# A second delta spread over the first at 26 of the 112 places of a state space kernel

### What is the reference?

```python
def _ssm_layer(x, A_log, Dp, W_dbc, W_dt, b_dt):
    A = -jnp.exp(A_log)
    dbc = jnp.einsum('ble,ce->blc', x, W_dbc)
    delta, Bm, Cm = jnp.split(dbc, [DT_RANK, DT_RANK + N_STATE], axis=-1)
    delta = jax.nn.softplus(jnp.einsum('blr,er->ble', delta, W_dt) + b_dt)
    dA = jnp.exp(delta[..., None] * A)
    dBx = (delta * x)[..., None] * Bm[:, :, None, :]
    def combine(c1, c2):
        a1, h1 = c1
        a2, h2 = c2
        return (a1 * a2, h1 * a2 + h2)
    _, hs = jax.lax.associative_scan(combine, (dA, dBx), axis=1)
    y = jnp.einsum('blen,bln->ble', hs, Cm)
    return y + Dp * x
...
for i in range(NUM_LAYERS):
    x = _ssm_layer(x, A_log[i], D[i], W_dbc[i], W_dt[i], b_dt[i])
    if i < NUM_LAYERS - 1:
        b, l, d = x.shape
        x = x[:, :l // 2 * 2].reshape(b, l // 2, 2, d).mean(axis=2)
```

### What was edited?

At the places named in `TWICE`, the spread is issued two times into the same slot. The second writes the same values over the first, and only the second raises the semaphore on which ScalarE waits. Places are counted through the three layers: 0 to 63, 64 to 95 and 96 to 111.

```diff
+TWICE = tuple(range(15, 19)) + tuple(range(25, 28)) + tuple(range(55, 66)) + tuple(range(80, 84)) + (97, 98, 110, 111)
...
             since = steps_since(i, stage, s)
             if since is not None:
                 pe.wait_ge(scanned, before(i, stage, STEPS) + s - since + 1)
+            if sum(STEPS[:stage]) + s in TWICE:
+                spread(ps_d[:, d_slot(stage, s), :], stage, s)
             spread(ps_d[:, d_slot(stage, s), :], stage, s).then_inc(d_ready, 1)
```

### Where does the old version spend its time?

One profiled execution on the slowest core, in us unless ns is written; L12 is line 12 of the kernel. 1 busy time (PEld: TensorE's weight loads), 2 busy tenths in 40 slices (PEclk: granted clock), 3 DMA queues, 4 the chain that ended last, 5 costly groups with the idle time before them and its releaser, 6 DMA issues. The chain is left out here.

```text
span 8852.1 us, 128988 instructions
## 1 busy us (share of the span) xinstructions
PE 6455.6 (73%) x42757; PEld 2670.3 (30%) x43074; DVE 7238.2 (82%) x7066; ACT 5470.5 (62%) x11302; POOL 6176.4 (70%) x4103
## 2 busy tenths in 40 slices
PE   5677777777777677777777777777776588878888
PEld 1222222222222222222222222222222366653333
DVE  6788888888889889888898888889887577755555
ACT  3566666666667667666676666666665455543333
POOL 4788888888888888888888888888887433320000
PEclk7788887787888888878888888888887555558888
DMA  4778888888888888878888888878886444430000
GB/s 157 246 262 268 268 265 267 272 267 267 265 273 273 271 272 276 270 263 269 269 277 268 272 265 274 268 265 271 274 268 223 129 115 113 112 92 6 8 7 7
DMA packets 979194, 1937.74 MB, mean 219 GB/s; under 512 B 583752, under 2 KB 666701, under 8 KB 978621
## 3 DMA queue, kind: packets, MB, share of 16 engines
q1 hardware_dynamic: 978621, 1930.59, 67.2%
HBM read 1459.47 MB, written 438.45 MB: 214 GB/s over the span
## 5 line engine op out<-in xcount | busy, mean ns | idle before, releaser
L691 DVE TENSOR_TENSOR_SCAN h<-ps_d,b_x 128x750 f32<-128x750 f32 (+1 forms) x3584 | 5901.0, 1701 | 743.0 <-ACT ps_d L597 313.2
L597 ACT ACTIVATE ps_d<-ps_d,decay 128x750 f32<-128x750 f32 (+2 forms) x6144 | 3482.1, 621 | 1958.6 <-PE ps_d L822 1943.0
L728 POOL TENSOR_TENSOR b_x<-b_x,b_in 128x750 f32<-128x750 f32 x2048 | 3290.5, 1649 | 627.6 <-DMA b_x<-u_rows 443.2
L822 PE MATMUL ps_d<-stack,pick 128*128 128x238 bf16 (+6 forms) x9411 | 2000.7, 322 | 1408.6 <-DVE h L691 1314.3
L731 POOL TENSOR_TENSOR b_x<-b_x,b_in 128x750 f32<-128x750 f32 (+1 forms) x1536 | 2473.4, 1643 | 540.3 <-DMA b_x<-u_rows 538.5
L851 PE MATMUL ps_y<-h,c_out 128*32 128x256 f32 x21504 | 1967.9, 454 | 562.1 <-DVE h L691 332.8
L822 PEld LDWEIGHTS ps_d<-stack,pick 128*128 128x128 bf16 x9728 | 728.1, 104 | 2973.9 <-DVE h L691 2092.0
L615 ACT ACTIVATE y_sb<-ps_y 128x512 f32<-128x512 f32 (+1 forms) x1408 | 826.9, 587 | 207.6 <-PE ps_y L851 197.8
L851 PEld LDWEIGHTS ps_y<-h,c_out 128*32 128x32 f32 x21504 | 496.1, 118 | 1397.7 <-ACT y_sb L615 519.0
L1645 POOL TENSOR_TENSOR root_ffn<-root_ffn,power_ffn 125x3 f32<-125x3 f32 x32 | 27.2, 849 | 711.3 <-DVE root_ffn L994 711.3
L1608 DVE TENSOR_TENSOR weighted<-ps_m,active 128x375 f32<-128x375 f32 x512 | 257.5, 545 | 305.0 <-ACT active L1490 302.3
(11 more groups left out here) (159 smaller groups left out, 5592.0 us busy)
## 6 DMA issues: line engine op xcount, KB each, us to landing
b_x<-u_rows SPq DMA_DIRECT2D x1536, 750.0 KB, 5.7
y_scratch<-y_sb SPq DMA_DIRECT2D x384, 768.0 KB, 7.1
b_x<-u_rows SPq DMA_DIRECT2D x256, 748.0 KB, 6.2
spread<-rel_sc SPq DMA_DIRECT2D x128, 423.0 KB
y_scratch<-y_sb SPq DMA_DIRECT2D x128, 384.0 KB, 4.7
pos<-spread SPq DMA_DIRECT2D x128, 280.5 KB
stack<-part SPq DMA_DIRECT2D x96, 187.5 KB, 5.8
y_nat<-y_scratch SPq DMA_DIRECT2D x1024, 12.0 KB, 4.0
```

The costliest lines, as they stand in the source:

```text
L597: last = act.activation(d, d, ACT.Exp, scale=decay[:, stage, e:e + 1])
L691: dve.tensor_tensor_scan(h[:, g % 2, place * wide:(place + 1) * wide], ps_d[:, d_slot(stage, s), 0:wide], b_x[:, slot, half:half + wide], ...
L728: last = pool.tensor_tensor(b_u, b_u, b_in[0][:, 0:n], ALU.mult)
L822: last = pe.matmul(to[:, a:b], pick[:, r, :], stack[stage][:, q, a - j * n:b - j * n], start=True, stop=True)
```

### How long did it take before?

| | |
|---|---|
| time, median of 3 | 8854.97 us |
| time of the profiled execution | 8854.23 us |
| its span | 8852.1 us |
| TensorE matmul busy | 6455.6 us (73%) |
| VectorE busy | 7238.2 us (82%) |
| ScalarE busy | 5470.5 us (62%) |
| GpSimd busy | 6176.4 us (70%) |
| mean granted clock of TensorE | 0.784 |
| granted clock, 400 to 6800 us | 0.81 |
| scans, L691 | 3584 x 1701 ns, 743.0 us idle before them |

### What happened to the run time?

Change in run time: -0.35%.

The change took 8821.15 us (median of 10 executions), the kernel before 8852.27 us (10 executions): a ratio of 0.9965, 95% interval 0.9955 to 0.9975. That is 31 us less, or about 1 us for each of the 32 pairs. The profiled execution took 8831.32 us, with a span of 8829.2 us against 8852.1 us. Its mean granted clock was 0.808 (0.784 before). It was 10 us slower than the median of its kernel, so the traces show 23 us of the 31.

A forecast was written before the change was run, and what follows sets the result against it. VectorE's scans were taken to bound the state space stage. Saving 3.2 us of exponential waits an iteration, less 1.3 us given back, nets 1.9 us x 32 = 60 us: 8795 us predicted, between 8700 and 8880.

The forecast's parts named there:

- What set the pace: State space stage: VectorE's scans set the pace; the change can win only their waits for ScalarE's exponential, 9.6 us an iteration.
- That the clock can be held: Ahead of places where TensorE's clock falls: added activity keeps it high for part of them, saving 3.2 us an iteration.
- the gain from the waits: Scans' waits for the exponential: about a third of 9.6 us an iteration saved, 3.2 us; net 1.9 us.
- given back: Doubled spreads meeting a low clock, and earlier scans only reaching the DMA wait sooner: some 1.3 us an iteration lost.
- The price of a doubled spread: TensorE: 26 added spreads of 0.5 us at 2.4 GHz, 13 us an iteration, mostly disappearing in idle time at high clock.
- Which places: Late spreads come where TensorE's clock has fallen; scans waited 1.81 us before one place and 1.25 us at another fall.
- The other side: Clock falls anyway; places doubled at low clock, above all 80 to 83, each add 0.8 us: about 8915 us; slower 0.24.

### Why was the prediction right in direction and about twice too large in size?

**The main cause.** The change makes the kernel 31 us faster (ratio 0.9965) mainly because the second products at places 55 to 65, around the end of layer 0, keep TensorE's clock up longer before the layer ends and bring it back sooner: 0.73 before and 0.84 after over these places. So the spreads of the layer that begins reach ScalarE and VectorE earlier, and the scans at places 66 to 79 wait 0.92 us an iteration for them instead of 1.71 us. With those 11 places alone doubled the ratio was 0.9969 (0.9956 to 0.9983) and this wait 0.72 us. With all 26 places doubled but the extra product 8 columns wide it was 1.0009: as many instructions, no more clock, no gain. With 15 full doubled spreads at places 36 to 50 it was 1.0008: more clock, at places where no scan waits for TensorE.

**What set the pace.** The forecast said that VectorE's scans do, and that the change can win only from their waits for a late exponential, 9.6 us an iteration. That held: scans stayed at 1702 ns, the waits for the exponential fell by 0.80 us an iteration and the iteration by 0.80 us. The wait for GpSimd's product fell too at one place, place 6 (4.11 to 3.71 us), but all waits for GpSimd together rose by 0.20 us.

**That the clock can be held.** The forecast expected the clock to stay up for part of the stretches where it fell. It did, for 13.0 of 78.7 us of low clock an iteration. The Trainium skill, TensorE: Matmul & The Clock Gate, Part 1, says that the throttled state is the default and that activity releases it. The rise with the full second products agrees (78.7 to 65.7 us of low clock); with second products only 8 columns wide it stayed at 78.6 us.

**The step that was mis-sized: the gain from the waits.** The forecast took a third of 9.6 us, 3.2 us, less 1.3 us given back, 1.9 us net, so 60 us for 32 pairs. Measured: waits for the exponential 10.28 to 9.48 us an iteration, and the iteration 0.8 us shorter in the profiled executions, 1 us by the medians. The saving before anything is given back was 1.8 us and not 3.2 us: 0.8 us at places 66 to 79, 0.6 us at 80 to 89 and 0.4 us at 0 to 54. The forecast took a third of the waits; about a sixth of them went, and about a sixth of the low clock. Given back were 1.0 us, near the forecast 1.3 us, as the waits at 90 to 111 grew. Without places 97, 98, 110 and 111 the scans from 96 on waited 0.95 us less than with them, so those four doubled spreads are behind this loss. Even so, that kernel's ratio was 0.9955 (0.9940 to 0.9970), not resolved from the change's: its waits for GpSimd's product, which a DMA feeds, were 12.26 us an iteration where the change has 11.50. A wait saved at one place may come back so as a wait for data at another, but this is not shown: the 8-column kernel, which saved only 0.3 us of waits for the exponential, had 12.17 us of them too.

**Low clock is not lost time.** Of 13.0 us of low clock removed, 0.8 us became time. By the Trainium skill, TensorE: Matmul & The Clock Gate, Terms, the penalty is about the throttled time x (1 - K/N), where K/N is the granted share of the clock; for the 13.0 us that would be an estimated 6.5 us (13.0 x 0.5). The measurement decides: here VectorE sets the pace, and most of TensorE's slow time hides behind 1.7 us scans, and the 15 places elsewhere removed 5.6 us of low clock for nothing.

**The price of a doubled spread.** The forecast took 0.5 us for the second one at the high clock, a whole spread; it is 0.32 us (0.81 less 0.49 us), since the second starts right behind the first. The Trainium skill, TensorE: Matmul & The Clock Gate, Back-to-back issue gap, gives N / 2.4 + 2.5 ns as the isolated gap of one matmul at the full clock, an estimated 0.318 us for pieces of 512 and 238 columns; the trace agrees with 0.32 us. The forecast's 13 us an iteration for all 26 was nearer, as many of them run at the low clock: the busy time of the spreads rose by 357.9 us (2000.7 to 2358.6 us), 11.2 us for each of the 32 pairs, and really somewhat less, as 3% of the spread products are missing from the trace before. TensorE's busy time as a whole rose by only 7.8 us an iteration (235.3 us from 400 to 6800 us, 30.2 iterations of 211.6 us), in part since its other products ran at the high clock more often (the output products took 68.4 us less, 1967.9 to 1899.5 us).

**Which places.** The forecast looked at the fall before place 80 and one near place 33. The one near 33 gave about 0.2 us an iteration (1.07 to 0.85 us), little more than the traces differ by where no spread near it is doubled (0.92 to 1.12 us). At 80 to 83 the wait hardly moved, 3.09 to 2.99 us, though 2.3 us of low clock went there (8.17 to 5.89 us); with only 55 to 65 doubled it was 2.88 us. Behind them, at 84 to 89, it fell from 0.65 to 0.15 us, of which half came without them (0.39 us with only 55 to 65 doubled). The best stretch, the end of layer 0, was one that the forecast did not single out. The scans wait for no exponential there before the change (0.00 us), but the low clock lasts into places where they do. So the forecast's reason held, a higher clock ahead of waits, but that most of it would be found there was luck.

**The other side.** The way to a slower kernel was that spreads doubled at a low clock, above all the four at 80 to 83, each put 0.8 us on the path. They did not: the wait at 82 rose by 0.16 us and that at 83 fell by 0.26 us. Single cases exist: at places 17 to 19 of one iteration three waits of 0.68, 2.09 and 0.46 us appeared. On the mean over 29 iterations the waits at 17 to 19 were 0.92 us against 1.16 us before, so they come to nothing. Where doubled spreads did cost something is the end of the iteration, the 0.95 us above.

**What stays open.** Whether places 80 to 83 add to 55 to 65 was not resolved: 0.9965 with both, 0.9969 with the latter alone, intervals overlapping. Places 15 to 18 and 25 to 27 alone gave 0.9984 (0.9974 to 0.9994). Whether they add this to the middle ones was not resolved either: those 22 places together gave 0.9955 (0.9940 to 0.9970), the 15 middle ones 0.9965 (0.9951 to 0.9979). Nor was it whether the kernel is better off without 97, 98, 110 and 111. No run delayed the spreads at 55 to 65 without streaming columns, so a part played by that delay is not excluded there; the same delay at places 36 to 50 gained nothing, and the waits right behind 55 to 65 fell where the clock had risen (places 66 to 71: 0.97 to 1.00, waits 0.56 to 0.18 us, with only 55 to 65 doubled). At 72 to 79 the waits halved too, with the mean clock at 0.89 in both, and why is open.

### What carries over to other kernels?

Redundant matmuls can pay when TensorE is not the engine that sets the pace, but only ahead of a place where a consumer waits for TensorE at its low clock. Look for the low stretch whose end overlaps such waits, not for the largest low stretch or the mean clock. Price the gain by the waits right behind each place and subtract those that the added products make: here 1.8 us of waits saved came to 0.8 us an iteration.

### What was not expected of the hardware?

As many added instructions and weight loads did not move the granted clock when the products were 8 columns wide: the low time was 78.55 us an iteration (before: 78.74 us), with full ones at the same places 65.71 us. And raising the granted clock by the same amount in two parts of the same loop (72.83 and 73.18 us of low time) gave 0.9969 in one and 1.0008 in the other.
